# First attention reordered, the second pair's attention begun at tile 9, and one of two low parts by TensorE and ScalarE in tiles 0 to 6

**Profile.** How to read it: one execution, slowest core, us unless ns; L and a number is a source line. 1 busy time by engine, 2 the same in 40 slices (tenths; PEclk the granted TensorE clock), 3 DMA queues, 4 the chain that set the end, 5 groups by cost and what they waited for, 6 DMA issues and landing times.

```text
span 809.5 us, 10866 instructions
## 1 busy us (share of the span) xinstructions
PE 764.6 (94%) x3708; PEld 634.3 (78%) x3708; DVE 546.9 (68%) x734; ACT 334.8 (41%) x588; POOL 328.5 (41%) x297
## 2 busy tenths in 40 slices
PE   1488889899999999999999999999999999999998
PEld 1487888898888888888888888888888888888886
DVE  6778589869974799459874798559965798530001
ACT  4577664544333442434333433443343433432121
POOL 4659644427332454217432453216422544211221
PEclk9999999999999999999999999999999999999999
DMA  7264432034100530042100430052101400010001
GB/s 227 80 201 141 121 87 71 27 97 139 53 0 6 177 104 0 0 146 87 52 0 25 156 104 0 0 174 74 37 0 45 150 13 0 0 53 0 1 2 52
DMA packets 34606, 54.68 MB, mean 68 GB/s; under 512 B 8112, under 2 KB 10160, under 8 KB 34576
## 3 DMA queue, kind: packets, MB, share of 16 engines
q1 hardware_dynamic: 34576, 54.32, 21.3%
HBM read 45.89 MB, written 8.42 MB: 67 GB/s over the span
## 4 chain that ended last, share of the span: by engine, by line
PE 83%; DVE 7%; ACT 3%; POOL 3%; issue 3%; DMA 0%; SPq 0%; DVEq 0%; POOLq 0%; ACTq 0%
PE y L1420 14%; PE y L1419 13%; PE acc L1437 13%; PE y L1417 13%; PE acc L1436 13%; PE acc L1435 13%; DVE past L1018 2%; POOL wq_dn L572 1%; PE acc L1359 1%; DVE den L1040 1%; DVE den L1063 1%; DMA x_odd<-in_lora_rows 0%; POOL x_even L546 0%; DVE den L1061 0%; DVE kv L1031 0%
## 5 line engine op out<-in xcount | busy, mean ns | idle before, releaser
L563 POOL TENSOR_TENSOR h_lo<-relu,h_hi 128x512 fp32r<-128x512 f32 (+1 forms) x137 | 177.9, 1299 | 368.5 <-ACT relu L790 350.1
L784 ACT ACTIVATE h_hi<-y,bias_up 128x512 fp32r<-128x512 f32 (+1 forms) x144 | 92.3, 641 | 321.1 <-PE y L1420 320.5
L1417 PE MATMUL y<-n_hi,up_hi 128*128 128x512 f32 (+1 forms) x576 | 213.2, 370 | 3.2 <-ACT relu L790 3.1
L1420 PE MATMUL y<-n_hi,up_lo 128*128 128x512 f32 (+1 forms) x576 | 215.1, 373 | 0.0
L1419 PE MATMUL y<-n_lo,up_hi 128*128 128x512 f32 (+1 forms) x576 | 213.4, 370 | 0.0
L1437 PE MATMUL acc<-h_lo,dn_hi 128*128 128x512 f32 (+1 forms) x576 | 213.2, 370 | 0.0
L1436 PE MATMUL acc<-h_hi,dn_lo 128*128 128x512 f32 (+1 forms) x576 | 212.7, 369 | 0.0
L1435 PE MATMUL acc<-h_hi,dn_hi 128*128 128x512 f32 (+1 forms) x576 | 212.1, 368 | 0.0
L1417 PEld LDWEIGHTS y<-n_hi,up_hi 128*128 128x128 f32 x576 | 108.8, 189 | 24.3 <-ACT relu L790 4.1
L1419 PEld LDWEIGHTS y<-n_lo,up_hi 128*128 128x128 f32 x576 | 108.8, 189 | 21.8
L1436 PEld LDWEIGHTS acc<-h_hi,dn_lo 128*128 128x128 f32 x576 | 108.3, 188 | 21.0
(11 more groups left out here) (140 smaller groups left out, 733.3 us busy)
## 6 DMA issues: line engine op xcount, KB each, us to landing
vin<-in_ctx_t SPq DMA_DIRECT2D x28, 256.0 KB, 5.0
mix<-in_x_t SPq DMA_DIRECT2D x24, 256.0 KB, 3.2
wq_up<-in_q_up SPq DMA_DIRECT2D x16, 256.0 KB, 2.9
wq_dn<-in_q_dn SPq DMA_DIRECT2D x16, 256.0 KB, 3.2
x_odd<-in_x_t SPq DMA_DIRECT2D x16, 256.0 KB, 3.4
out<-x_even SPq DMA_DIRECT2D x16, 256.0 KB, 5.5
out<-x_odd SPq DMA_DIRECT2D x16, 256.0 KB, 5.5
bc<-scratch SPq DMA_DIRECT2D x6, 512.0 KB, 4.2
```

Source lines behind the costliest of these rows:

```text
L563: nc.gpsimd.tensor_tensor(h_lo[s][:, part], relu[:, relu_columns(js, i)], h_hi[s][:, part].bitcast(F32), ALU.subtract).then_inc(hlo_done, 1)
L784: nc.scalar.activation(h_hi[s][:, part], y1[i % 2][:, cols], ACT.Relu, bias=bias_up[:, i:i + 1]).then_inc(hhi_done, 1)
L1417: nc.tensor.matmul(y1[i % 2][:, cols], up_hi[:, k, cut], n_hi[:, k, cols], start=(k == 0), stop=False)
L1420: last = nc.tensor.matmul(y1[i % 2][:, cols], up_lo[:, k, cut], n_hi[:, k, cols], start=False, stop=(k == KT - 1))
```

**Timings so far.**

| | before |
|---|---|
| median of 3 runs | 811.37 us (811.17 to 811.85) |
| profiled execution | 811.27 us, span 809.5 us |
| TensorE matmul, busy | 764.6 us, 94% of the span |
| VectorE busy | 546.9 us, 68% |
| ScalarE busy | 334.8 us, 41% |
| GpSimd busy | 328.5 us, 41% |
| granted TensorE clock | 1.00 in all slices |

**Task.**

```python
def wkv(time_decay, time_first, k, v):     # per channel, along the sequence
    w, u = -exp(time_decay), time_first
    aa, bb, pp = 0, 0, -1e38
    for kt, vt in (k, v):
        ww = u + kt
        q = maximum(pp, ww)
        e1, e2 = exp(pp - q), exp(ww - q)
        y_t = (e1 * aa + e2 * vt) / (e1 * bb + e2)
        ww2 = pp + w
        q2 = maximum(ww2, kt)
        e1b, e2b = exp(ww2 - q2), exp(kt - q2)
        aa, bb, pp = e1b * aa + e2b * vt, e1b * bb + e2b, q2

# x, ctx: (16, 256, 512) float32; hidden size 2048
x = x + wkv(time_decay, time_first, layernorm(x), ctx)
n = layernorm(x)
w_up = ((w_up_q - 7.5) * repeat(w_up_scale, 64, axis=1)).T
w_down = ((w_down_q - 7.5) * repeat(w_down_scale, 64, axis=1)).T
h = relu(n @ w_up + b_up + n @ w_up_lora_a @ w_up_lora_b)
x = x + (h @ w_down + b_down + h @ w_down_lora_a @ w_down_lora_b)
```

**Modification.** In tiles 0 to 6, TensorE subtracts the high part of the up or down unit `n` (the even one) in its PSUM bank, by a product with the negated identity, and ScalarE copies what is left as the low part; VectorE did this part before. In the start, VectorE takes the statistics of the second sequence after the first attention, does the last product and subtraction of it and one of the two norms; loads and GpSimd's steps are reordered. Steps of the second pair's attention stand earlier in every engine's order, with two exponentials kept in SBUF instead of PSUM. The diff, cut: semaphores, the rest of the loads, GpSimd's loop and the other operand of `denominator` and `exp_scaled` are left out.

```diff
+def low_by_act(n):
+
+    return EARLY <= n < EARLY + 14 and n % 2 == 0
+
+
+def lows(n):
+
+    by_act = sum(low_by_act(m) for m in range(n))
+    return n - by_act, by_act
...
+            sp.dma_start(par[:, 0, :], decay).then_inc(par_in, 16)
+            sp.dma_start(par[:, 1, :], first).then_inc(par_in, 16)
             for j in FIRST:
                 load_mix(0, j)
-            sp.dma_start(par[:, 0, :], decay).then_inc(par_in, 16)
-            sp.dma_start(par[:, 1, :], first).then_inc(par_in, 16)
+            sp.dma_start(rows_raw, lora_rows).then_inc(lora_in, 16)
+            load_cols(0)
+            load_v(0, FIRST, 0)
...
-            ln1(1, SECOND)
             weight_scale(3)
             residual(0, FIRST, 1)
             wkv(0, FIRST, 2)
             residual(0, FIRST, 2)
-            wkv(0, FIRST, 3)
-            residual(0, FIRST, 3)
             weight_scale(4)
+            ln1(1, SECOND)
             ln2(0, FIRST)
             weight_scale(5)
...
+            def weight_low(n):
+
+                i = unit(n)
+                act.wait_ge(sub_done, (n - EARLY) // 2 + 1)
+                if not is_down(n):
+                    ks, hs = up_part(i)
+                    nc.scalar.activation(up_lo[:, ks, hs], weight_bank[n][:].rearrange("p (k h) -> p k h", k=KT // 2),
+                                         ACT.Copy).then_inc(wla_done, 1)
+                else:
+                    nc.scalar.activation(dn_lo[:, i, :], weight_bank[n][:], ACT.Copy).then_inc(wla_done, 1)
...
             weight_hi(2)
             weight_centre(4)
+            weight_hi(3)
+            cols_split(1)
             act.wait_ge(ln1_done, 2)
             exp_k(2)
             exp_k(3)
-            weight_hi(3)
-            weight_centre(5)
             exp_scaled(1, SECOND, 0)
-            cols_split(1)
-            norm(0, FIRST, acc)
+            norm(0, FIRST, FIRST[:1], acc)
             for k in range(KT):
                 norm_hi(0, FIRST, k, n_bank[k])
+            weight_centre(5)
             kv_scaled(1, SECOND, 0)
             exp_scaled(1, SECOND, 1)
             seed(1, SECOND, 0)
...
             for i in range(HT):
                 n = EARLY + 2 * i
                 hidden(0, FIRST, i)
-                if i == 3:
-                    kv_scaled(1, SECOND, 2)
-                    seed(1, SECOND, 2)
                 if i == 6:
                     kv_scaled(1, SECOND, 3)
                     seed(1, SECOND, 3)
-                if i == 11:
+                if i == 8:
                     exp_c(2, 0, True)
-                    exp_scaled(2, ALL, 0)
+                    exp_scaled(2, ALL, 0, True)
+                if i == 10:
+                    kv_scaled(2, ALL, 0)
+                    seed(2, ALL, 0)
+                    exp_c(2, 1, True)
                 if n < 2 * HT:
                     weight_hi(n)
                 if n + 2 < 2 * HT:
                     weight_centre(n + 2)
+                if low_by_act(n):
+                    weight_low(n)
                 if n < 2 * HT:
                     weight_hi(n + 1)
                 if n + 2 < 2 * HT:
                     weight_centre(n + 3)
                 if i in (0, 4):
                     cols_split(i // 4 + 2)
-                if i == 1:
+                if i == 2:
                     kv_scaled(1, SECOND, 1)
                     exp_scaled(1, SECOND, 2)
                     seed(1, SECOND, 1)
                 if i == 3:
+                    kv_scaled(1, SECOND, 2)
                     exp_scaled(1, SECOND, 3)
+                    seed(1, SECOND, 2)
                 if i == 8:
-                    norm(1, SECOND, turn)
+                    norm(1, SECOND, SECOND, turn)
                 if i in (9, 10):
                     for k in (2 * (i - 9), 2 * (i - 9) + 1):
                         norm_hi(1, SECOND, k, turn[k % 2])
+                if i == 10:
+                    exp_scaled(2, ALL, 1, True)
+                if i == 11:
+                    kv_scaled(2, ALL, 1)
+                    exp_c(2, 2, True)
+                    seed(2, ALL, 1)
+                    exp_scaled(2, ALL, 2)
                 if i == 12:
-                    exp_c(2, 1, True)
-                    kv_scaled(2, ALL, 0)
-                    seed(2, ALL, 0)
-                    exp_scaled(2, ALL, 1)
-                if i == 13:
-                    exp_c(2, 2, True)
+                    exp_c(2, 3, True)
+                if i == 14:
+                    kv_scaled(2, ALL, 2)
+                    exp_scaled(2, ALL, 3)
                 if i == 15:
-                    kv_scaled(2, ALL, 1)
-                    seed(2, ALL, 1)
+                    seed(2, ALL, 2)
 
             for i in range(HT):
                 hidden(1, SECOND, i)
-                if i == 0:
-                    exp_c(2, 3, True)
-                    exp_scaled(2, ALL, 2)
                 if i == 1:
-                    kv_scaled(2, ALL, 2)
+                    kv_scaled(2, ALL, 3)
                 if i == 2:
-                    seed(2, ALL, 2)
-                    exp_scaled(2, ALL, 3)
-                if i == 4:
-                    kv_scaled(2, ALL, 3)
                     seed(2, ALL, 3)
+                if i == 6:
+                    sum_high(2)
                 if i == 8:
-                    sum_high(2)
-                if i == 10:
                     for c in range(KT):
                         square(2, c)
+                if i == 9:
+                    square_high(2)
                 if i == 11:
-                    square_high(2)
-                if i == 13:
                     root_seed(2)
...
+            def norm(u, j, bank):
+                dve.wait_ge(ln2_done, u + 1)
+                nc.vector.tensor_scalar(xin[:, j, :], bank[j % 2][:], rstd2[:, j:j + 1], shift2[:, j:j + 1],
+                                        ALU.mult, ALU.add).then_inc(n_done, 1)
+
+            def attended(u, js, c):
+
+                done = KT * u + c
+                y = mix[:, js[0]:js[-1] + 1, c * P:(c + 1) * P]
+                dve.wait_ge(num_done, done + 1)
+                dve.wait_ge(wkv_done, done)
+                nc.vector.tensor_tensor(y, y, den[:, den_columns(js, c)].rearrange("p (j t) -> p j t", t=P),
+                                        ALU.mult).then_inc(wkv_done, 1)
+                dve.wait_ge(wkv_done, done + 1)
+                dve.wait_ge(x_half[u], 16 * KT)
+                dve.wait_ge(res_done, done)
+                x1 = x_even[:, c, columns(js)].rearrange("p (j t) -> p j t", t=P)
+                nc.vector.tensor_tensor(x1, x1, y, ALU.subtract).then_inc(res_done, 1)
...
             stats1(0, FIRST, [mix[:, j, :] for j in FIRST], FIRST)
+            split_rows()
+            cols_lo(0)
             dequantise(0)
-            split_rows()
-            stats1(1, SECOND, [mix[:, j, :] for j in SECOND], SECOND)
             dve.wait_ge(par_done, 2)
             for c in range(KT):
                 denominator(0, FIRST, c)
                 finish(0, FIRST, c)
-                if c == 0:
-                    cols_lo(0)
+            attended(0, FIRST, KT - 1)
+            stats1(1, SECOND, [mix[:, j, :] for j in SECOND], SECOND)
+            norm_stats(0, FIRST, acc)
             weight_lo(0)
             weight_lo(1)
-            norm_stats(0, FIRST, acc)
+            cols_lo(1)
+            norm(0, 1, acc)
             denominator(1, SECOND, 0)
-            cols_lo(1)
             for k in range(KT):
                 norm_lo(0, FIRST, k, n_bank[k])
             weight_lo(2)
...
 
 
 
-            prepare_up(0)
             sums(1, SECOND, 0)
             prepare_dn(0)
             refine(1, SECOND, 0)
             numerator(1, SECOND, 0, True)
-            prepare_up(1)
+            stats1(2, ALL, tokens1[:2], range(0, 2))
+            prepare_dn(1)
+            stats1(2, ALL, tokens1[2:], range(2, 4))
             denominator(1, SECOND, 1)
-            prepare_dn(1)
+            prepare_dn(2)
             sums(1, SECOND, 1)
-            prepare_up(2)
             refine(1, SECOND, 1)
             numerator(1, SECOND, 1, True)
-            prepare_dn(2)
+            prepare_dn(3)
             denominator(1, SECOND, 2)
-            prepare_up(3)
-            stats1(2, ALL, tokens1[:2], range(0, 2))
-            prepare_dn(3)
-            stats1(2, ALL, tokens1[2:], range(2, 4))
-            prepare_up(4)
             sums(1, SECOND, 2)
             prepare_dn(4)
             refine(1, SECOND, 2)
             numerator(1, SECOND, 2, True)
-            prepare_up(5)
             cols_lo(2)
             prepare_dn(5)
             denominator(1, SECOND, 3)
-            prepare_up(6)
             sums(1, SECOND, 3)
             prepare_dn(6)
             refine(1, SECOND, 3)
...
             prepare_up(7)
             cols_lo(3)
             prepare_dn(7)
+            normal1(0, bc_of(1))
             prepare_up(8)
             norm_stats(1, SECOND, turn)
             prepare_dn(8)
-            prepare(9)
```

(149 more changed lines are left out.)

20 lines of the change are left out of this document (10 added, 10 removed).

**Effect.** The kernel now needs 1.3% more time.

| | before | after |
|---|---|---|
| median | 811.52 us (811.17 to 811.85, 4 runs) | 821.98 us (821.08 to 822.81, 4 runs) |
| ratio | 1 | 1.0129, 95% interval 1.0111 to 1.0146 |
| span of the profiled execution | 809.5 us | 821.0 us |

What follows compares the result with a forecast made beforehand. TensorE, busy throughout once filled, was taken to set the end, so only its idle time before about 155 us could be won: 811.4 - 1.6 + 1.6 - 0.8 - 2.5, about 808.1 us, range 803.8 to 812.2.

Steps and rivals of the forecast that it cites:

- the second pair's attention begun at tile 9: Second pass: ScalarE no longer holds up relu with attention steps waiting for VectorE; 2.5 us of TensorE's 3.1 us waits won.
- the other side: ScalarE waits in its low copy, VectorE gives low parts late: 0.5 us for each of 12 tiles, 813.5 us; slower 0.21.
- The second pass: TensorE's three waits for relu there, 3.1 us, were forecast to shrink by 2.5 us.
- The start: Chain through every engine before the first pass: 1.9 us less, 0.3 us perhaps taken back by GpSimd's first norm; 1.6 us net.
- the statistics for which I had counted nothing either way: Start: second sequence's statistics (1.29 us plus aggregate) leave VectorE's way into the first attention but return ahead of second norm's; counted nothing.
- The norm on ScalarE: Start: of ScalarE's two norms, 1.45 us together, one runs beside the other on VectorE; 0.7 us won.
- The low parts: First pass: seven 512-column matmuls add 1.6 us on TensorE; VectorE loses seven low parts, 0.8 us given back.
- my sum of 0.8 us: Net cost of the first pass's low parts: 1.6 us more on TensorE, 0.8 us given back.

**Why the prediction was wrong.**

I forecast 808.1 us and a faster kernel; it took 822.0 us. The step that failed is the second pair's attention begun at tile 9: I counted 2.5 us that it frees in the second pass and put its cost in the first pass at nothing. It is the main cause of the loss: with this attention put back where it was, and all else as changed, the kernel took 812.6 us, so beginning it early costs 9.4 us of the 10.5.

What it does: from the start of tile 9 to that of tile 14 of the first pass VectorE did 31.3 us of work instead of 18.0, and the tiles took 41.6 us instead of 28.2. TensorE got two long waits that it did not have before, 4.5 us for the norm's low parts and 6.4 us for a scaled unit. Of the 13.4 us, 8.9 are more idle time of TensorE and 4.5 are slower work: the same 184 matmuls kept it busy 27.85 us instead of 23.32, at a mean granted clock of 0.80.

VectorE was 64% busy in these tiles before and had 10.1 us idle. That was no room to be filled at will: 9.7 us of it were waits for ScalarE's high copies, in a ring (TensorE's transposes, ScalarE's high copy and centring, VectorE's low part, GpSimd's scaling, TensorE again) in which each engine works in order. A step of the attention put between two parts of the ring delays the low part behind it, and ScalarE, whose logarithm needs VectorE's denominator, delays its high copies behind that. Where the steps stand matters: better places on ScalarE in tiles 10 to 12 gave 819.3 us, with the longer wait down from 6.4 to 2.0 us, and on VectorE in tile 10 as well 818.1 us. There the wait for the low parts vanished, and one of 3.5 us came at the next high copy. The order of those steps is thus 3.9 us of the loss; 818.1 - 812.6 = 5.5 us stayed with both moved. In that run the tiles were still 7.5 us longer than before, 4.0 us by slower work of TensorE (mean clock 0.87) and 3.5 us by its idle time. How much of the idle time is VectorE's work itself and how much the hand-overs to ScalarE wasn't separated.

I had named this as the other side, ScalarE held up in its low copy and VectorE fuller from tile 9 and giving its low parts late, at 0.5 us for each of 12 tiles and 813.5 us (808.1 and 12 x 0.5 make 814.1). It was right in kind for VectorE, wrong in that it put the first blame on ScalarE's low copy, and 0.5 us a tile was far too little: from tile 9 to tile 15 alone 13.7 us were lost.

The half clock I hadn't counted at all. After each long wait the granted clock was 0.50, 1.2 GHz. With the first wait filled by 34 matmuls of no use it stayed 1.00, and the time from the start of tile 10 to that of tile 12 was 14.6 us instead of 16.9. But only 0.5 us of it reached the end (821.5 instead of 822.0 us), which is within the scatter: 1.1 us went in tile 12 and 1.4 us in the second pass, and tiles 13 and 14 gave 1.0 us back. By the counts behind the second wait, 25 matmuls in about 5.3 us where the full clock does 27 in 3 us, the half clock there cost about 2.5 us more; this is an estimate. The Trainium skill (TensorE: Matmul & The Clock Gate, HAM oscillation) says that a gap of idleness throws TensorE back to half rate, so that the stretch behind it starts slow; the 0.50 behind both waits agrees.

The second pass was right in its mechanism: the 3.1 us of waits for relu, of which I counted 2.5 us as won, are gone. From the start of the first pass's tile 15 to that of its own the pass took 47.0 us instead of 51.8, 4.9 us less. A part of that goes with the delay ahead of it: where ScalarE's better order made the first pass 6.6 us shorter, the second took 49.2 us, 2.6 us less than before, and a wait of 1.7 us for relu was back. What the early attention would win without any delay in the first pass isn't shown. It can't outweigh what the first pass lost.

The start: I forecast 1.6 us less, and it was the wrong sign. TensorE's first up product began at 41.2 us instead of 40.0. With the new start alone the kernel took 812.8 us, 1.4 us more than the kernel before beside it. The timeline before has

```profile
33.28 1.30 DVE L1086 BATCH_NORM_STATS2 st<-acc 128x6 f32<-128x512 f32 x2 [1.05 <-PE acc L1394]
```

and that of the changed kernel

```profile
1.65 0.90 SPq L361 DMA_DIRECT2D mix<-in_x  x2
...
4.45 0.69 DVE L1035 BATCH_NORM_STATS2 st<-mix 128x6 f32<-128x512 f32 x1 [4.45 <-DMA mix<-in_x]
...
10.34 1.09 PE L1447 MATMUL turn<-ident,mix 128*128 128x128 f32 x4 [10.34 <-ACT mix L709]
...
32.71 1.28 DVE L1035 BATCH_NORM_STATS2 st<-mix 128x6 f32<-128x512 f32 x2
...
34.29 1.26 DVE L1118 BATCH_NORM_STATS2 st<-acc 128x6 f32<-128x512 f32 x2
...
35.95 1.52 ACT L709 ACTIVATE mix<-mix,ln_row 128x512 f32<-128x512 f32 x2 [3.58 <-POOL ln_row L533]
...
38.62 0.77 ACT L769 ACTIVATE x_odd<-acc,shift,rstd 128x512 f32<-128x512 f32 x1
```

The two decay loads now stand ahead of the x tiles; the first statistics began 1.0 us later (3.46 us before), the first transposes 1.5 us later (8.88 before). But that was made up by the end of the first attention: TensorE's last transposes of it began at 32.85 us, against 32.77 before. The loss comes behind it, in the statistics for which I had counted nothing either way. Those of the second sequence (32.71 us) now stand directly ahead of the norm's, which begin 1.0 us later, at 34.29 instead of 33.28 us. The norm on ScalarE is indeed halved, 0.77 us instead of 1.45, but it begins at 38.6 us instead of 36.8: GpSimd's norm of the second sequence and ScalarE's exponentials of it stand in front of it too. This is read from the two timelines; no run took the steps of the start apart.

The low parts: I gave TensorE 1.6 us more for seven matmuls and 0.8 us back, out of 5.9 us of waits for GpSimd's scaling in the kernel before. Of these, three with 1.6 us lie behind tile 9, where the low parts didn't change. Where such a subtraction stands behind a wait it holds the next transpose back by 0.34 us (46.06 to 46.40), not 0.232, and TensorE waits for the high copy ahead of it: with the attention put back 4.9 us in five waits in tiles 0 to 8, where it has no wait for a scaled unit any more. With VectorE making all low parts, and the attention put back as well, there are 5.7 us in six waits for scaled units in the same tiles. So 812.6 us with them and 812.8 us without are the same, and with the early attention they look like a gain (822.0 against 823.7 us). Net, my sum of 0.8 us was too dark.

**What to carry to other kernels.**

Idle time of an in-order engine is no room by itself: ask what ends it. Here VectorE was 64% busy, and nearly all of its idle time was waiting inside a ring of hand-overs with the bounding engine. 13.3 us of work put into its order made the stretch 13.4 us longer; better places for a few steps brought that down to about 7.5 us, but not to nothing. Moving work from a later stretch where the same engine is fuller looks like levelling; price the waits it makes in the earlier one. Count the half clock behind the bounding engine's waits as well (4.5 of the 13.4 us here), and don't expect all of it back when a wait is filled: 2.4 us were won on the spot and 0.5 us at the end.

**What the runs showed of the hardware that was not expected.**

The clock fell behind much shorter waits than 4.5 us too, and not each time. With the attention put back TensorE's longest wait for relu is 1.8 us as before, and behind it, at the same place of the second pass, stands the first of these rows, of that kernel:

```profile
145.00:150.00 5.00, 5.00 (x31) 5.00 (x31) 4.86 (x5) 0.99 (x3) 4.73 (x4) 0.66 0.00 0
150.00:155.00 5.00, 5.00 (x43) 4.96 (x42) 3.71 (x8) 2.31 (x5) 1.07 (x3) 1.00 0.01 3
```

31 matmuls instead of 43; the kernel before has the same wait of 1.8 us and 1.00 in all slices, and the kernel with the new start alone has such a wait too and takes its second pass as fast as before (48.92 and 48.96 us between the starts of tile 0 and tile 15). From tile 15 of the first pass to tile 15 of the second the run with the dip lost 0.96 us (52.80 against 51.84 us). It had been only 0.57 us behind, so most of what is left with the attention put back, in this profiled run, is the dip and not the start. That run is the longest of its kernel's ten (810.76 to 812.81 us); how many of the others have the dip isn't shown.

The same run has another dip in the first pass, behind a wait of 2.15 us for a high copy that ends at 65.6 us:

```profile
65.00:70.00 5.00, 4.39 (x24) 4.31 (x25) 2.47 (x4) 4.13 (x9) 3.78 (x5) 0.69 0.43 136
```

The kernel with ScalarE's order changed has the same wait of 2.15 us, ending at 66.3 us, and 1.00 in that row. What sets off the dip in the one run and not in the other stays open.

The clock's column also doesn't say all of the start. In the first tile matmuls of 256 columns start 0.21 us apart up to 42.7 us before and up to 43.9 us after, and 0.12 us apart from the second tile on, while the row of either kernel reads 1.00. So TensorE's first matmuls ran at little more than half of their later pace in both.
